# Keeping the q, k, v buffers past their stage, and spreading the rounding of the weights over the last quad

### What does this kernel compute?

```python
mod = (_silu(c) @ wmod).reshape(2, 6, 1, -1)
sa, ca, ga, sb, cb, gb = (mod[:, i] for i in range(6))
ga = (2 * (ga >= 0) - 1) * jnp.maximum(jnp.abs(ga), 0.25)      # gb likewise
h = _layernorm(x) * (1 + ca) + sa
x = x + ga * attention(h)                # q, k, v = h @ w_attn + b_attn; softmax, causal; @ w_proj + b_proj
h = _layernorm(x) * (1 + cb) + sb
x = x + gb * ffn(h)                      # ffn: fp4_linear(silu(fp4_linear(h, w_gate)) * fp4_linear(h, w_up), w_down)

def fp4_quant_dequant(x):                # fp4_linear rounds both its factors with this
    xb = x.reshape(shape[:-1] + (shape[-1] // 16, 16))
    scale = jnp.maximum(jnp.max(jnp.abs(xb), axis=-1, keepdims=True) / 6.0, 1e-12)
    idx = jnp.searchsorted(_MID, jnp.abs(xb / scale))
    return (_GRID[idx] * jnp.sign(xb / scale) * scale).reshape(shape)
```

### What was edited?

The split parts and v of the front block move into a buffer that outlives it, so the block no longer ends with a wait for their stores; that wait is at the start of quad 3. v and y lie in DRAM by rows of 256 channels: one v store for 512 rows replaces four, and a y load of the last block reads whole rows. The second set of q and k loads of quad 0 goes into groups 5 and 6 (six each) in place of 5, 6 and 7 (four each). The ones in k are written in eight pieces, one for each group of the front block. The raw weights are loaded in quads 1, 2 and 3, and each stage of the rounding of each piece gets a step of the last quad; the pass that took two or three VectorE operations (the scaled absolute value) becomes an Abs on ScalarE.

```diff
-TERMS = [(0, 0), (0, 1), (1, 0), (1, 1), (0, 2), (2, 0)]
+TERMS = [(0, 0), (0, 1), (0, 2), (1, 0), (1, 1), (2, 0)]
...
-    v_dram = nc.dram_tensor("v_quads", [NQUAD, T, QC], F32, kind="Internal").ap()
-    y_dram = nc.dram_tensor("y_quads", [NQUAD, T, QC], F32, kind="Internal").ap()
+    v_dram = nc.dram_tensor("v_rows", [B, T, C], F32, kind="Internal").ap()
+    y_dram = nc.dram_tensor("y_rows", [B, T, C], F32, kind="Internal").ap()
...
-            spare=sb("spare", [P, SPARE]),
+            spare=sb("spare", [P, SPARE]), spare2=sb("spare2", [P, 8 * 1024]),
...
-        parts = sb("parts", [P, 2, M, 3, GT], BF16)
-        vs = sb("vs", [P, 2, TG, C])
+        spare2 = kept["spare2"]
+        parts = spare2[:, 0:6 * 1024].bitcast(BF16).rearrange("p (u m t n) -> p u m t n", u=2, m=M, t=3)
+        vs = spare2[:, 6 * 1024:8 * 1024].rearrange("p (u t c) -> p u t c", u=2, t=TG)
...
                 sp.wait_ge(v_ok, 2 * n + 2)
-                for t in range(TG):
-                    sp.dma_start(v_dram[b * NG:(b + 1) * NG, i * GT + t * P:i * GT + (t + 1) * P, :]
-                                 .rearrange("g p d -> p g d"),
-                                 vs[:, u, t, :].rearrange("p (g d) -> p g d", d=QC)).then_inc(v_out[u], 16)
+                sp.dma_start(v_dram[b, i * GT:(i + 1) * GT, :].rearrange("(t p) c -> p t c", p=P), vs[:, u, :, :])\
+                  .then_inc(v_out[u], 16)
                 if n == NG:
+
                     for w in range(2):
                         sp.wait_ge(parts_out[w], 16 * M * (NG // 2))
+                        sp.wait_ge(v_out[w], 16 * (NG // 2))
                     load_pieces(sp, kept, qs_dram, ks_dram, 0, 0, 0, PIECES)
-                if n > NG:
-                    per = len(PIECES) // (N - NG - 1)
-                    first = per * (n - NG - 1)
-                    load_pieces(sp, kept, qs_dram, ks_dram, 0, 0, 1, PIECES[first:first + per])
+                if NG < n < NG + 3:
+                    load_pieces(sp, kept, qs_dram, ks_dram, 0, 0, 1, PIECES[6 * (n - NG - 1):6 * (n - NG)])
             sp.wait_ge(misc_in, 32)
-            for u in range(2):
-                sp.wait_ge(parts_out[u], 16 * M * (N // 2))
-                sp.wait_ge(v_out[u], 16 * TG * (N // 2))
...
+                pool.wait_ge(rstd_ok, n + 1)
+                pool.memset(kept["k_in"][KR:KRM, n, :].bitcast(F32), TWO_ONES).then_inc(consts, 1)
+                pool.wait_ge(consts, 3 + n)
...
-PREP_EARLY = 4
+RAW_AT = 24
+
+
+SCALE_AT = {3: 0, 9: 1, 11: 2, 14: 3, 20: 4, 22: 5}
+NORM_AT = {4: 0, 12: 1, 13: 2, 16: 3, 24: 4, 25: 5}
+BIG_AT = {5: 0, 13: 1, 15: 2, 17: 3, 25: 4, 27: 5}
+ROUND_AT = {6: 0, 14: 1, 16: 2, 18: 3, 26: 4, 28: 5}
+BACK_AT = {7: 0, 15: 1, 17: 2, 19: 3, 27: 4, 29: 5}
+GATES_AT, ROW_AT = 30, 32
...
+                if kind == "last":
+                    if s in ROUND_AT:
+                        weight_round(dve, own, ROUND_AT[s])
+                    if s in SCALE_AT:
+                        weight_scale(dve, own, SCALE_AT[s])
+                    if s == GATES_AT:
+                        gates(dve, own)
...
+        def weight_scale(dve, chain, i):
+            src, nb, xn, big, xk, am, scale, inv = piece(i)
+            dve.wait_ge(raw_in, 48)
+            chain(dve.tensor_reduce(am, blocks(src), AX.X, ALU.max, apply_absolute_value=True))
+            chain(dve.tensor_scalar(scale, am, GROW / 6.0, 1e-12 * GROW, ALU.mult, ALU.max))
+            dve.reciprocal(inv, scale).then_inc(scaled, 1)
+
+        def weight_normalise(pool, i):
+            src, nb, xn, big, xk, am, scale, inv = piece(i)
+            pool.wait_ge(scaled, i + 1)
+            need(pool, rounded, i - 1)
+            pool.tensor_tensor(blocks(xn), blocks(src), widen(inv), ALU.mult).then_inc(normed, 1)
+
+        def weight_big(act, i):
+            src, nb, xn, big, xk, am, scale, inv = piece(i)
+            act.wait_ge(normed, i + 1)
+            need(act, rounded, i - 1)
+            act.activation(big, xn, ACT.Abs, scale=UP * BELOW).then_inc(magic, 1)
+
+        def weight_round(dve, chain, i):
+            src, nb, xn, big, xk, am, scale, inv = piece(i)
+            dve.wait_ge(magic, i + 1)
+            need(dve, quantised, i - 1)
+            chain(dve.scalar_tensor_tensor(out=xk, in0=big, scalar=FLOOR, in1=xn, op0=ALU.max, op1=ALU.subtract))
+            dve.scalar_tensor_tensor(out=xk, in0=big, scalar=FLOOR, in1=xk, op0=ALU.max, op1=ALU.subtract)\
+               .then_inc(rounded, 1)
+
+        def weight_back(pool, i):
+            src, nb, xn, big, xk, am, scale, inv = piece(i)
+            pool.wait_ge(rounded, i + 1)
+            pool.tensor_tensor(blocks(src), blocks(xk), widen(scale), ALU.mult).then_inc(quantised, 1)
...
+                if kind == "last" and s in BIG_AT:
+                    weight_big(act, BIG_AT[s])
...
-            pool.memset(k_in[KR:KRM, :, :], 1.0).then_inc(consts, 1)
-            pool.wait_ge(consts, BUFS + 1)
...
+                    if kind == "last":
+                        if s in BACK_AT:
+                            weight_back(pool, BACK_AT[s])
+                        if s in NORM_AT:
+                            weight_normalise(pool, NORM_AT[s])
+                        if s == ROW_AT:
+                            add_row()
```

More of the change, by code:

```diff
@@ L10 @@
+import struct
 from contextlib import ExitStack
@@ L46 @@
 BUFS = 2
+TWO_ONES = struct.unpack("<f", struct.pack("<I", 0x3F803F80))[0]
 SPARE = 2 * WA * C + CT * I
@@ L113, in block_kernel @@
             nhalf=sb("nhalf", [P, 4]),
-            spare=sb("spare", [P, SPARE]),
+            spare=sb("spare", [P, SPARE]), spare2=sb("spare2", [P, 8 * 1024]),
+            parts_out=[keep.enter_context(nc.semaphore(f"parts_out{u}")) for u in range(2)],
+            v_out=[keep.enter_context(nc.semaphore(f"v_out{u}")) for u in range(2)],
             qk_in=[keep.enter_context(nc.semaphore(f"qk_in{j}")) for j in range(2)],
@@ L160, in weight_moves @@
     return moves
[L163 to L208, removed]
 def front_phase(nc, kept, x, w_attn, b_attn, w_proj, b_proj, c, wmod, qs_dram, ks_dram, v_dram):
@@ L250, in front_phase @@
         v_mm, v_ok = sem("v_mm"), sem("v_ok")
-        parts_out = [sem(f"parts_out{u}") for u in range(2)]
-        v_out = [sem(f"v_out{u}") for u in range(2)]
+        parts_out, v_out = kept["parts_out"], kept["v_out"]
         block = ctx.enter_context(nc.Block())
@@ L331, in _ @@
                     pool.wait_ge(second_ok, M * n + m + 1)
+                    need(pool, parts_out[n % 2], 16 * M * (n // 2))
                     pool.tensor_tensor(parts[:, n % 2, m, 2, :], rest[:, m, :], parts[:, n % 2, m, 1, :],
@@ L378, in take_v @@
                 b, i, u = where(n)
-                need(dve, v_out[u], 16 * TG * (n // 2))
+                need(dve, v_out[u], 16 * (n // 2))
                 for j in range(2):
@@ L514, in _ @@
                     mm.then_inc(v_mm, 1)
-PIECES = [(r, side) for r in range(len(TERMS)) for side in range(2)]
+PIECES = [(r, side, TERMS[r][side]) for r in range(len(TERMS)) for side in range(2)]
 def load_pieces(sp, kept, qs_dram, ks_dram, G, place, j, pieces):
     lo, hi = [(0, GT), (GT, T)][j]
-    for r, side in pieces:
+    rows, heads = slice(G * QC, (G + 1) * QC), slice(place * QUAD, (place + 1) * QUAD)
+    for r, side, t in pieces:
         dst, dram = ((kept["q_in"], qs_dram), (kept["k_in"], ks_dram))[side]
-        sp.dma_start(dst[r * HD:(r + 1) * HD, bass.ds(place * QUAD, QUAD), lo:hi],
-                     dram[TERMS[r][side], bass.ds(G * QC, QC), lo:hi].rearrange("(h d) n -> d h n", d=HD))\
-          .then_inc(kept["qk_in"][j], 16)
+        sp.dma_start(dst[r * HD:(r + 1) * HD, heads, lo:hi],
+                     dram[t, rows, lo:hi].rearrange("(h d) n -> d h n", d=HD)).then_inc(kept["qk_in"][j], 16)
 STEPS = [(qb, kt) for qb in range(NG) for kt in range((qb + 1) * GT // P)]
@@ L549 @@
 HALF = 20
-LOADS = {2 + i: (0, PIECES[3 * i:3 * i + 3]) for i in range(4)} | {6 + i: (1, PIECES[i:i + 1]) for i in range(12)}
+LOADS = {2 + i: (0, PIECES[4 * i:4 * i + 4]) for i in range(3)} | {6 + i: (1, PIECES[i:i + 1]) for i in range(12)}
 TURN_AFTER, Y_AFTER = 6, 3
@@ L664, in attention_phase @@
         pieces = weight_pieces(kept)
-        scratch = [{k: sb(f"{k}_w{i}", [P, n]) for k, n in
-                    (("am", 64), ("inv", 64), ("back", 64), ("xn", 1024), ("big", 1024), ("xk", 1024))}
-                   for i in range(2)]
+        wide = kept["spare2"][:, 0:6 * 1024].rearrange("p (i k n) -> p i k n", i=2, k=3)
+        small = kept["spare2"][:, 6 * 1024:6 * 1024 + 18 * 64].rearrange("p (i k n) -> p i k n", i=6, k=3)
         sT = banks[:, 0:4, :]
@@ L677, in attention_phase @@
         raw_in, prep_own = sem("raw_in"), sem("prep_own")
-        scaled, normed, rounded, quantised = (sem(n) for n in ("scaled", "normed", "rounded", "quantised"))
+        scaled, normed, magic, rounded, quantised = (sem(n) for n in ("scaled", "normed", "magic", "rounded", "quantised"))
```

(148 more changed lines are left out.)

5 lines of the change are left out of this document (1 added, 4 removed).

### What did one profiled run look like?

How to read it: one execution, slowest core, us unless ns; L and a number is a source line. 1 busy time by engine, 2 the same in 40 slices (tenths; PEclk the granted TensorE clock), 3 DMA queues, 4 the chain that set the end, 5 groups by cost and what they waited for, 6 DMA issues and landing times. The chain is left out here.

```text
span 1368.8 us, 43657 instructions
## 1 busy us (share of the span) xinstructions
PE 1252.0 (91%) x18856; PEld 761.2 (56%) x18856; DVE 1160.7 (85%) x2209; ACT 724.0 (53%) x989; POOL 308.5 (23%) x351
## 2 busy tenths in 40 slices
PE   7995689999999999999999999999627999999998
PEld 4663235556556655555655655654224666666665
DVE  3763999999999999999999999999846988888884
ACT  1451047766667666766767766767512333333332
POOL 1553310011011021020020020012343333333432
PEclk9997889999999999999999999999868999999999
DMA  3889122022122121131141131300001111111100
GB/s 93 230 235 203 41 60 62 15 61 58 24 57 54 24 62 48 24 68 42 23 74 38 23 75 36 71 11 7 6 15 43 39 35 46 34 38 42 34 27 20
DMA packets 115461, 75.27 MB, mean 55 GB/s; under 512 B 75352, under 2 KB 108122, under 8 KB 115290
## 3 DMA queue, kind: packets, MB, share of 16 engines
q1 hardware_dynamic: 111578, 69.57, 21.4%
q10 hardware_dynamic: 3712, 3.15, 0.7%
HBM read 47.13 MB, written 25.56 MB: 53 GB/s over the span
## 5 line engine op out<-in xcount | busy, mean ns | idle before, releaser
L868 DVE TENSOR_REDUCE part_max<-banks 128x1 f32<-128x512 f32 (+3 forms) x1120 | 700.4, 672 | 59.8 <-PE banks L799 40.0
L941 ACT ACTIVATE probs<-banks 128x1024 f32<-128x1024 f32 (+3 forms) x640 | 541.9, 896 | 266.0 <-PE banks L823 265.1
L794 PE MATMUL banks<-k_in,q_in 96*32 96x512 bf16 (+3 forms) x5120 | 445.5, 354 | 31.7 <-PEq L219 16.1
L769 PE MATMUL banks<-probs,v_in 128*32 128x256 f32 (+2 forms) x4608 | 338.7, 369 | 15.8 <-POOL probs L993 14.4
L823 PE MATMUL banks<-q_in,k_in 99*32 99x512 bf16 (+3 forms) x5120 | 348.5, 349 | 3.5 <-ACT probs L941 2.2
L993 POOL TENSOR_SCALAR_AFFINE_SELECT probs<-probs 128x512 f32<-128x512 f32 x128 | 82.8, 647 | 718.4 <-ACT probs L941 718.3
L794 PEld LDWEIGHTS banks<-k_in,q_in 96*32 96x32 bf16 x5120 | 146.7, 96 | 154.1 <-DVE part_max L868 55.4
L769 PEld LDWEIGHTS banks<-probs,v_in 128*32 128x32 f32 x4608 | 134.9, 110 | 98.2 <-POOL probs L993 18.9
L823 PEld LDWEIGHTS banks<-q_in,k_in 99*32 99x32 bf16 x5120 | 131.7, 97 | 97.9 <-ACT probs L941 14.7
L799 PE MATMUL banks<-mask_q,identb 128*32 128x128 bf16 x2048 | 110.0, 224 | 0.0
L1395 PE MATMUL banks<-wdT_g,h2T 128*128 128x256 f32 (+1 forms) x384 | 94.8, 389 | 4.3 <-ACT h2T L1321 4.3
(11 more groups left out here) (137 smaller groups left out, 1149.4 us busy)
## 6 DMA issues: line engine op xcount, KB each, us to landing
q_in<-q_parts SPq DMA_DIRECT2D x48, 192.0 KB, 3.8
k_in<-k_parts SPq DMA_DIRECT2D x48, 192.0 KB, 3.7
q_parts<-parts SPq DMA_DIRECT2D x16, 384.0 KB, 3.9
k_parts<-parts SPq DMA_DIRECT2D x16, 384.0 KB, 5.3
v_quads<-vs SPq DMA_DIRECT2D x32, 128.0 KB, 4.1
v_stage<-v_quads SPq DMA_DIRECT2D x8, 512.0 KB, 4.6
y_quads<-ys SPq DMA_DIRECT2D x32, 128.0 KB, 2.1
yt<-y_quads SPq DMA_DIRECT2D x32, 128.0 KB, 2.3
```

Of the source, the lines that this page charges most:

```text
L769: mm = pe.matmul(o_ps[32 * h:32 * h + 32, lo:hi], v[:, kt, h, :], probs[:, s % 2, h, lo:hi], start=(kt == 0 and half == 0), stop=(kt == (q ...
L794: mm = pe.matmul(banks[c:c + STRIP, bank, at:at + keys], q_in[0:KR, first + i, q0 + c:q0 + c + STRIP], k_in[0:KR, first + i, j * GT:j * GT ...
L868: dve.reduce_max(part_max[:, qb % 2, h0:h0 + nh, t, j:j + 1], banks[:, bank, 0:nh * keys].rearrange("p (h k) -> p h k", h=nh), AX.X).then_ ...
L941: act.activation(probs[:, s % 2, 2 * p:2 * p + 2, lo:GT], sT[:, 2 * p:2 * p + 2, lo:GT], ACT.Exp)\
```

### How long did it take before?

| | before |
|---|---|
| time, median of 3 (lowest to highest) | 1371.09 us (1369.86 to 1372.35) |
| the profiled execution: its time, its span | 1370.31 us, 1368.8 us |
| busy over the span: PE, DVE, ACT, POOL | 1252.0, 1160.7, 724.0, 308.5 us |
| mean granted TensorE clock | 0.969 |

### Faster or slower?

New time over old: 0.9827, so faster.

| | before | after |
|---|---|---|
| time, median of 4 (lowest to highest) | 1371.36 us (1369.86 to 1372.35) | 1347.2 us (1345.77 to 1350.52) |
| ratio, 95% interval | | 0.9827 (0.9815 to 0.984) |
| span of the profiled execution | 1368.8 us | 1344.9 us |
| busy PE, DVE, ACT, POOL | 1252.0, 1160.7, 724.0, 308.5 us | 1263.0, 1134.6, 730.6, 300.3 us |

The kernel became 24 us faster. TensorE is busy 11 us longer although it runs the same 18,856 matmuls, so its busy time can't be read as work done. That agrees with the Trainium skill, "Trainium Kernel Development and Optimization", the paragraph on reading a trace, which calls matmul busy time a bad metric because matmuls are pipelined.

A forecast was written before the change was run, and what follows sets the result against it. VectorE was taken to set the attention block's pace, so gains lie where VectorE or TensorE stands still. Terms -11 -7 -10 -18 +14 +1.5 -2 gave about -33, so 1338 us, range 1325 to 1351.

The forecast's parts named there:

- The passes of four pieces in the last quad cost 14 us: First 20 steps of last quad: four rounding pieces at 4.4 us make 17 us, little absorbed by slack: plus 14.
- Passes of VectorE and GpSimd hold each other up there: Last quad's first half: SBUF passes block each other, ScalarE and TensorE wait; 40 us over the 14, 1378 us; slower 0.02.
- The wait for the mask goes, 10 us: Last quad: with the rounding spread, TensorE's 10.31 us wait for GpSimd's mask goes: minus 10.
- Two Abs passes in ScalarE's half cost 1.5 us: Last quad: two shorter Abs passes in the half where ScalarE is busy: plus 1.5 us.
- The pause at the end of attention shrinks by 18 us: After attention: of TensorE's 23.61 us idle, last y, its store and three row copies leave 5 us: minus 18.
- The front block's end comes 11 us sooner: First seam: one v store, no last-step loads, no landing wait leave 4 to 6 of 16.14 us: minus 11.
- Without the one memset the cast takes its usual time, 8 us less; the eight pieces cost 1 us: Attention start: 8.08 us cast held up by GpSimd's 13.75 us memset; eight pieces in front block: minus 8, plus 1.
- A shorter pause leaves TensorE's clock higher afterwards, 2 us: After a shorter pause TensorE's clock stays higher: minus 2 us.

### Why the prediction came out as it did

The forecast was 1338 us, 33 us less than before; measured were 1347.2 us, 24 us less. The direction held. Of the missing 9 us the passes in the last quad made up 8, the end of the front block 4, and the feed-forward block 3; some 6 us came back from steps that went better than forecast, so that the time is within the forecast's range owes something to errors that cancel.

The main cause of the measured outcome: the pause of TensorE behind the attention block became 18.5 us shorter, the pause ahead of it together with the wait for VectorE's long cast 15.6 us, and the wait for a mask inside it 10.1 us; the spread rounding pays some 20 us of that back, because four of its six pieces stand in steps where VectorE is already full. With VectorE's passes of these pieces cut to 16 columns the kernel took 1326.9 us, 20.3 us less; with GpSimd's and ScalarE's passes cut instead it took 1341.43 us, of which 4.1 us were saved in that quad.

- *The passes of four pieces in the last quad cost 14 us.* Mis-sized. The three wide and two small passes of a piece were priced at 4.4 us and take 4.4 us; that is 17.5 us for four. The step that failed is the discount: the forecast took 3 us off for slack in VectorE, and instead of slack there was a surcharge. The first 24 steps became 21.8 us longer. Two casts of 16 columns waited 1 us each for GpSimd, and a scaling 0.7 us. While VectorE worked on the pieces, TensorE waited 1.76 and 4.26 us for it, the granted clock fell to 0.50 for two stretches of some 6 us, and there VectorE waited 0.59 us for each of five groups of matmuls. In all VectorE stood idle 5.4 us up to its last maximum, where it was 2.0 us before. Without VectorE's passes of these pieces the whole quad took 20.2 us less (89.08 against 109.32 us), with the clock at 1.00.
- *Passes of VectorE and GpSimd hold each other up there* (named as the way to slower, 40 us). It happens, but small: with GpSimd's and ScalarE's passes of the four pieces cut the quad took 4.1 us less.
- *The wait for the mask goes, 10 us.* Right: 10.31 us became 0.20 us.
- *Two Abs passes in ScalarE's half cost 1.5 us.* Not seen as a loss: ScalarE was busy 27.66 us in the last 16 steps where it was 26.40 us, but the steps took 11.6 us less, 1.4 us more than that wait gave. The granted clock there was 1.00 where it was 0.88 before; that this is the 1.4 us wasn't tested. With two further pieces there the same steps took 5.5 us longer. Their two Abs passes are 2.1 us of that, and 2.08 us ScalarE waited for a GpSimd pass with its exponentials behind it; the rest wasn't separated.
- *The pause at the end of attention shrinks by 18 us.* Right: 18.5 us. The last y, its store and the row copies leave a pause of 5.08 us. With the old rounding put back alone the pause of 23.16 us and the mask wait of 10.30 us returned, and the kernel took 1356.66 us.
- *The front block's end comes 11 us sooner.* Mis-sized: 6.9 us. The pause of TensorE went from 16.14 to 7.25 us, more than the 4 to 6 us that were to be left, and the front block's matmuls ended 2.0 us later (117.07 against 115.04 us). The queue of SyncE was not free: with six loads in each of two groups, single issues took up to 4.42 us while the DMA engines' mean busy share was 1.02 in that stretch, and the last store was issued at 122.24 us, later than the 119.78 us of before. What ends the pause now is one store of 1.56 us, where it was stores of 7.43 us and four loads behind them. No run took back the moved loads or the change of the stores alone, so what each is worth, and what made the queue late, stays open.
- *Without the one memset the cast takes its usual time, 8 us less; the eight pieces cost 1 us.* Right in the mechanism: the cast went from 8.08 to 0.17 us, TensorE's way to the first mark of quad 0 became 8.7 us shorter, and with the single memset put back the cast took 8.08 us again and ended with the memset. The kernel then took 1354.58 us, 7.4 us more. The pieces cost about 2 us rather than 1: without them TensorE began the attention block at 122.01 us instead of 124.32 us (123.65 to 125.49 us in the five kernels that have them, one execution each). The Trainium skill has this as an exclusive lock ("SBUF — State Buffer", section "Who interferes with whom"): VectorE and GpSimd share one pair of ports, a cast can be in a mode that needs it, and whichever comes second is blocked until the first is done. The trace agrees to 0.02 us, since the cast ended at 137.64 us and the memset at 137.62 us. By the same section a reduction never contends, and the maxima, which read TensorE's result banks, kept their pace under the memset (eleven in 6.22 us, with it and without it).
- *A shorter pause leaves TensorE's clock higher afterwards, 2 us.* Wrong, and no row had priced it. The feed-forward block took 351.85 us against 350.43, with TensorE busy 336.9 us in it against 332.4 for the same matmuls. After the short pause of 5.08 us the granted clock was 0.50 until 1018 us, 25 us into the block; before, after 23.61 us, it was 1.00 ten to fifteen us into the block, fell again to 0.50 and rose for good at about the same distance. The pause's length alone doesn't decide it: with VectorE's passes of the four pieces cut the pause was 5.07 us too, the clock rose, fell and rose as before, and the block took 350.4 us.

What the passes cost hangs on their place. With two of the four pieces moved behind step 20 of the last quad, and nothing left out, the kernel took 1338.84 us (ratio to before 0.9769, 0.9746 to 0.9791), 8.4 us less: in the last 16 steps VectorE has no maxima, and before the move it stood idle there for 18 of 30 us.

### What carries over to other kernels?

Before work is spread into steps of a pipeline, ask for each step which engine's instructions follow each other without a gap there; here a pass on that engine cost its whole length and more (20.2 us for 17.5 us of passes), since TensorE, which then waited, lost clock and came late itself. Look for a single long instruction of GpSimd where a tiny VectorE instruction takes microseconds: cutting it into pieces and moving them under a stage that another engine sets gave back 7.4 us of a wait of 8.8 here. And look at what stands in a queue ahead of the last store: here the store became 5.9 us shorter, but was issued 2.5 us later.

### What did the runs show of the hardware?

The wait of a VectorE cast for GpSimd was seen at several sizes and each time ended with the GpSimd instruction, among them 8.08 us behind a memset of 13.75 us, and 1.23 us behind a multiplication of 1.93 us, whose end (886.84 us) is 0.03 us before the cast's (886.87 us). The same casts took 0.17 and 0.18 us where those instructions were gone or short. It isn't casts alone: with the single memset put back, the subtraction behind the cast took 1.06 us instead of 0.18 and ended at 137.68 + 1.06 = 138.74 us, where a GpSimd copy ended at 137.68 + 1.04 = 138.72 us; and the scaling of 0.90 us ended at 927.22 us, the GpSimd multiplication beside it at 927.16 us.

TensorE's clock fell to half in the middle of a busy stretch, after waits of 0.95 and 1.76 us close together and during one of 4.26 us (means of 0.89, 0.77 and 0.66 in three windows of 10 us, against 1.00 in the kernel with VectorE's passes of the four pieces cut). The start of the feed-forward block showed two courses of the clock in kernels whose code in it is the same but for one constant. In two kernels it stayed at 0.50 for 25 us, and the block took 351.85 and 351.88 us; in the others it rose, fell again and rose for good, and the block took 350.3 to 350.6 us, in one 351.4 us. Which of the two an execution takes was not found.
